# x cast by its load DMA and transposed by one DMA per 128x1024 tile, in a post-layernorm block with windowed attention

**Profile.** The page is one execution under the profiler, slowest core; times in us unless marked ns, Lnnn a source line. Parts: engine busy times, 40 slices in busy tenths (PEclk is TensorE's granted clock), DMA queues, the critical chain, the costliest instruction groups (busy, mean ns, idle before and its releaser), DMA issues.

```text
span 2374.2 us, 37168 instructions; the slowest of 8 cores (2352.8 to 2374.2 us)
## 1 busy us (share of the span) xinstructions
PE 1763.9 (74%) x12733; PEld 907.2 (38%) x12924; DVE 803.8 (34%) x1902; ACT 855.2 (36%) x1381; POOL 419.6 (18%) x297
## 2 busy tenths in 40 slices
PE   0117696878879697887879787887969787887965
PEld 0003344444444343444434343444434443444432
DVE  1112333434333333424333433434333343423332
ACT  2200414244342524334242424335252424334253
POOL 0010112112121212111031212211131211211111
PEclk9978788888979797888979788897879888887977
DMA  6521111102011111101111110101111110201000
GB/s 190 166 50 42 28 45 31 60 16 66 19 36 45 43 48 29 62 14 38 40 45 45 35 56 27 64 11 35 45 46 45 32 58 17 74 11 36 10 19 36
DMA packets 111294, 107.60 MB, mean 45 GB/s; under 512 B 89602, under 2 KB 89602, under 8 KB 111108
## 3 DMA queue, kind: packets, MB, share of 16 engines
q1 hardware_dynamic: 101892, 71.66, 10.6%
q0 software_dynamic: 9216, 33.56, 3.6%
HBM read 54.81 MB, written 33.55 MB: 37 GB/s over the span
## 4 chain that ended last, share of the span: by engine, by line
PE 62%; ACT 15%; DVE 9%; issue 6%; DMA 5%; SPq 2%; ACTq 1%; DVEq 0%; POOL 0%; POOLq 0%
PE p L394 12%; PE p L488 11%; PE p L649 10%; PE ps L649 10%; ACT ep L733 8%; PE ps L671 5%; PE p L671 5%; DVE y L454 4%; ACT aofm L544 3%; PE u L813 3%; PE ps L426 2%; ACT outb L581 2%; PE u L769 2%; DVE y L514 2%; SPq L605 2%
## 5 line engine op out<-in xcount | busy, mean ns | idle before, releaser
L712 PE MATMUL ps<-qfm,kfm 64*128 64x128 bf16 x1792 | 177.3, 253 | 222.2 <-ACT ep L733 218.8
L544 ACT ACTIVATE aofm<-y 128x1024 bf16<-128x1024 f32 x128 | 135.3, 1057 | 569.7 <-DVE y L454 412.7
L526 POOL DMA_DIRECT2D out<-outb x64 | 36.7, 573 | 1663.1 <-DVE x2fm L414 1610.9
L733 ACT ACTIVATE ep<-ps 128x512 bf16<-128x512 f32 x496 | 296.1, 597 | 83.3 <-PE ps L712 8.4
L488 PE MATMUL p<-wt,x2fm 128*128 128x512 bf16 x961 | 302.4, 484 | 8.8 <-issue 6.8
L394 PE MATMUL p<-wo,aofm 128*128 128x512 bf16 x960 | 287.3, 465 | 18.4 <-issue 18.3
L681 ACT CAST v_sb<-p 128x512 bf16<-128x512 f32 x64 | 37.5, 585 | 556.1 <-PE p L671 556.1
L712 PEld LDWEIGHTS ps<-qfm,kfm 64*128 64x128 bf16 x1792 | 109.2, 107 | 271.1 <-issue 266.3
L488 PEld LDWEIGHTS p<-wt,x2fm 128*128 128x128 bf16 x1024 | 119.0, 121 | 174.4 <-issue 120.1
L432 DVE CAST xr<-ps 32x128 bf16<-32x128 f32 x64 | 17.8, 279 | 494.4 <-PE ps L426 494.4
L394 PEld LDWEIGHTS p<-wo,aofm 128*128 128x128 bf16 x1024 | 113.9, 117 | 175.9 <-issue 114.4
(11 more groups left out here) (90 smaller groups left out, 2085.9 us busy)
## 6 DMA issues: line engine op xcount, KB each, us to landing
x_sb<-x SPq DMA_DIRECT2D x16, 2048.0 KB, 9.3
out<-outb POOLq DMA_DIRECT2D x64, 512.0 KB, 3.1
xfm<-xb SPq DMA_TRANSPOSE x512, 2.3
y<-Wq SPq DMA_DIRECT2D x8, 512.0 KB, 4.5
y<-Wk SPq DMA_DIRECT2D x8, 512.0 KB, 4.1
y<-Wv SPq DMA_DIRECT2D x8, 512.0 KB, 4.1
y<-Wo SPq DMA_DIRECT2D x8, 512.0 KB, 4.2
y<-Wf SPq DMA_DIRECT2D x8, 512.0 KB, 4.3
```

The lines of the kernel that those rows point to most:

```text
L544: tok = kb.emit("ac", lambda e: e.activation(aofm[:].rearrange("p c f -> p (c f)"), ybuf[:], AF.Square, accum_out=cols[:, C_VAR:C_VAR + 1] ...
L712: e.matmul(b[:, r:r + 128], ks, qs, start=True, stop=True))
L733: tok = kb.emit("ac", lambda e, b=bank, g=g: e.activation(ep[:, g, :], b[:], AF.Exp, scale=0.125), waits=bres.rd() + eres.wr(), inc="ac")
```

**Old kernel.**

| | before |
|---|---|
| median of 3 runs | 2363.27 us (2362.22 to 2363.33) |
| span of the profiled execution, slowest core (core 6) | 2374.2 us |
| spans of the other cores in it | 2352.8 to 2372.8 us |
| mean granted TensorE clock, core 6 | 0.847 |
| PE / ACT / DVE / POOL busy, share of the span | 74% / 36% / 34% / 18% |
| transposes of x: instructions, median duration on SyncE | 512, 1.233 us |
| DMA packets in all, HBM read | 111294, 54.81 MB |

**Computes.**

```python
def reference(x, Wq, bq, Wk, bk, Wv, bv, Wo, bo, W, b, V_r, C):   # x: (16, 4096, 1024) fp32
    def attn(x):                       # 16 heads of 64; windows of 128, each sees itself and the one before
        q, k, v = x @ Wq + bq, x @ Wk + bk, x @ Wv + bv
        out = local_attn(split(q), split(k), split(v))   # causal softmax, scale 64**-0.5
        return merge(out) @ Wo + bo
    def ffn(x):
        return x @ W.T + b + (x @ V_r) @ C.T             # rank 32 correction
    x = layernorm(x + attn(x))
    x = layernorm(x + ffn(x))
    return x
```

**Modification.**

`xb` is no longer cast on GpSimd out of `x_sb`: for every window a DMA issued from GpSimd reads 128x1024 of x from HBM a second time and writes it as bf16 (`x_sb` is still loaded, for the residual add). Each of the four bf16 loads has its own semaphore. And each 128x1024 tile is transposed by one DMA in place of eight.

```diff
@@ semaphores @@
-                          "dt0", "dt1")}
+                          "dt0", "dt1", "xc0", "xc1", "xc2", "xc3")}
@@ cast_xb @@
         def cast_xb(stc):
-            parc = stc % 2
             for w2 in range(STW):
                 xres = R[f"xb{w2}"]
-                tok = kb.emit("gp", lambda e, w2=w2, p_=parc:
-                              e.tensor_copy(out=xb[:, w2, :],
-                                            in_=x_sb[:, p_, w2, :]),
-                              waits=R[f"x{parc}"].rd() + xres.wr(), inc="gp")
-                R[f"x{parc}"].did_rd(tok)
+                row = (stc * STW + w2) * W
+                tok = kb.emit("gp", lambda e, w2=w2, r=row: e.dma_start(
+                    out=xb[:, w2, :], in_=x_h[r:r + W, :]),
+                    waits=xres.wr(), inc=f"xc{w2}", n=16)
                 xres.did_wr(tok)
-                xw = R["xfm"].wr() if w2 == 0 else []
-                for c in range(NCH):
-                    tok = kb.emit("sy", lambda e, w2=w2, c=c: e.dma_start_transpose(
-                        xfm[:, c, w2 * W:(w2 + 1) * W],
-                        xb[:, w2, c * 128:(c + 1) * 128]),
-                        waits=xres.rd() + xw, inc="dt0", n=16)
-                    xw = []
+                tok = kb.emit("sy", lambda e, w2=w2: e.dma_start_transpose(
+                    xfm[:, :, w2 * W:(w2 + 1) * W], xb[:, w2, :]),
+                    waits=xres.rd() + (R["xfm"].wr() if w2 == 0 else []),
+                    inc="dt0", n=16)
             batch_end = ("dt0", kb.cnt["dt0"])
```

More of the change, by code:

```diff
@@ L36, in __init__ @@
                     "di0": 0, "di1": 0, "dx0": 0, "dx1": 0, "dc": 0,
-                    "do0": 0, "do1": 0, "dt0": 0, "dt1": 0}
[2 rows of a table added]
         self.hwm = {}
```

**Outcome.** Run time went down by 1.5%.

| | before | after |
|---|---|---|
| median of 3 runs | 2363.27 us | 2327.09 us (2325.62 to 2328.22) |
| ratio | | 0.9847, 95% interval 0.9828 to 0.9866 |
| spans of the cores in the profiled execution | 2352.8 to 2374.2 us | 2317.3 to 2324.1 us |

Faster by 36.2 us, 1.5%. Cores 6 and 7 of the profiled execution before ran at a lower granted clock (0.847 against 0.852), so its core 4, undisturbed (2362.5 us), stands for it where whole spans are compared; the slowest core after is core 4 as well.

A forecast was written before the change was run, and what follows sets the result against it. The prediction took TensorE's 38.8 us wait for transposes at the start as the limit, TensorE being mostly busy later; 139 + 24 + 2.3 = 165 us gave some 27 us gained, forecasting 2338 us (2323 to 2354 us).

The forecast's parts named there:

- the gain lies at the start alone: Program start: TensorE's only wait for the transposed tile, 38.8 us; the 15 later stages have 17 us spare and gain nothing.
- GpSimd's cast, 5.36 us a stage, was hidden: Later stages: GpSimd's cast of 5.36 us a stage is hidden, so nothing is gained there.
- the first transpose starts 11 us earlier: First stage: bf16 loads let the first transpose start near 139 us, not at 150.18 us, gaining 11 us.
- one wide transpose takes near 6 us: SyncE's 128x1024 transpose: estimated near 6 us each, between eight small ones at 9.84 us and 3 us or less.
- the bound that the prediction had named for a fixed cost: SyncE's wide transpose: 3 us or less if a fixed cost of each instruction is most of the 1.23 us.
- the 24 us that the prediction added up: First stage: the time allowed for the four wide transposes, with each near 6 us.
- the lower of its two bounds: Program start: with transposes of 3 us or less, projections start when setup ends, near 155 to 157 us; 36 to 38 us gained.
- The sum's 27 us: Program start: 139 + 24 + 2.3 (landing) = 165 us for the first projection, a gain of some 27 us.
- the slower case: Wide transpose of 14.8 us: start 7 us later, 15 later stages each wait 5 us or more, near 2450 us; chance 0.08.
- the 5 us named: Each of the 15 later stages: a wait of 5 us or more if four wide transposes take 56 us.

**Why the prediction was right, and where its sum was off.**

Predicted were 2338 us (2323 to 2354 us), measured 2327.09 us. The main cause of the 36.2 us is that a DMA transpose costs SyncE about the same time whatever its width: 1.233 us for 128x128, 1.285 us for 128x1024 (medians). Four in place of 32 took the transposes off the one place where TensorE waited for them, the start of the program: from the end of the setup to the first projection it was 35.4 us before and 0.2 us after, on the mean of the cores. With the wide transposes alone these are 2.3 us, and the kernel gained 31.4 us; with the casting load alone 26.0 us, and it gained 8.7 us.

- *That the gain lies at the start alone, and that the 15 later stages give nothing.* Right. From the first to the last of the Wq projections it takes 2004.9 us before and 2003.0 us after; with the change in all stages but the first, 2003.8 us, and only 2.6 us gained in all. That GpSimd's cast, 5.36 us a stage, was hidden is part of this.
- *That the first transpose starts 11 us earlier, because the bf16 load waits neither for the fp32 load nor for the cast.* Right in kind, too large: 148.7 us before and 141.1 us after on the mean of the cores, 7.6 us. The estimate took the slowest core's 150.18 us, 1.5 us above the mean, and left out that the casting loads slow the setup's small loads: eight of them took SyncE 4.06 to 6.05 us to issue beside casting loads and 3.73 to 3.75 us before, and with the next eight that is 1.5 us on the mean. The setup's last transpose itself came 0.5 us later. With the casting load alone, the projections start 5.3 us earlier.
- *That one wide transpose takes near 6 us, between eight small ones (9.84 us) and mostly fixed cost (3 us or less).* This is the step that was off, the mis-sized term. The median is 1.285 us, well inside the bound that the prediction had named for a fixed cost. In the first stage, the only one where TensorE waited, the four took 12.13 us and not the 24 us that the prediction added up (10.6 to 13.1 us over the cores). The first two of them, 5.85 and 3.12 us, ran while the 2 MB fp32 load was in flight (142.28 to 152.08 us; the casting loads had landed by 142.01 us), and the other two took 1.25 and 1.23 us; with the wide transposes alone, which come after that load, the four took 5.72 us. Even so the last landed at 157.60 us, before the setup's last copy ended (159.90 us): the projections start at 160.42 us, where the prediction had 165 us. So the lower of its two bounds came true, the start at the end of the setup (named as 155 to 157 us, measured 157.4 us on the mean). The Trainium skill, page "DMA: Bandwidth & Descriptors", section "Rules for kernel authors", advises to coalesce small transfers since under 64 KB one pays mostly overhead; the trace agrees for the issue of transposes: 32 KB take SyncE 1.233 us and 256 KB 1.285 us.
- *What was not in the sum.* The end of the program: 8.6 us from the last store to the end before, 5.0 to 5.2 us after. GpSimd's closing drain, the last work of its program, takes 5.29 us before and 1.69 us after.
- *Small slips that bore on nothing.* The sum's 27 us would give 2336 us, not 2338 us. For the slower case, a wide transpose of 14.8 us, four are 59.2 us and not 56 us. Against the 60 us from the first transpose of a later stage to its first reader these and 2.3 us to landing leave a wait of 1.5 us; for the 5 us named the transposes would have to start later than before, which was not worked out. No run tests it.

The terms by the runs: 33.5 us at the start (190.9 to 157.4 us, mean of the cores) and 3.6 us at the end give 37.1 us, against 36.2 us measured; the prediction had 27 us and 0. Against the end of the setup the two halves of the change do not add up (33.1 and 9.4 us alone, 35.2 us together), because with both the start is bounded by the setup: after the whole change TensorE waits for a transpose on no core. That a wide transpose would be worse than eight small ones, the way to a slower kernel, did not happen anywhere: a first-stage tile held for 5.85 us was the worst.

**What to carry to other kernels.**

Count DMA transposes, not the bytes in them: as long as the issue of each costs the same, one wide transpose replaces eight small ones at a fraction of the time of the issuing queue, here four in 7.24 us for 32 in 42.78 us in a later stage. But this pays only where somebody waits for the tile; here that was once in 16 stages, and 15/16 of the saved issue time, some 35 us in each stage, bought nothing. Once such a wait is removed look for the next bound: here the setup's last copies ended 1.2 to 4.2 us after the last transpose had landed, so no faster transpose could gain more.

**What the runs showed of the hardware that was not expected.**

- The issue time of a DMA transpose on SyncE is nearly flat in its width (medians of 1.233 us for 128x128, 1.285 us for 128x1024), while its time to landing grows from 2.3 us to 3.2 us with the wide transposes alone, and to 4.4 us beside casting loads.
- Wide transposes issued while a 2 MB load was in flight occupied SyncE for longer: 5.85 and 3.12 us for the first two, on every core 4.2 to 5.9 and 3.0 to 3.3 us, and 1.23 to 1.35 us each on the same core where they came after that load had landed. That the load is the cause was not tried by itself. The four of a later stage, with the waits between them, took 7.2 us beside casting loads and 5.9 us without (core 4, medians of 15 stages).
- GpSimd's closing drain took 5.29 us when it had issued 64 DMAs, with or without the wide transposes, 1.53 us when it had issued 124, and 1.69 us when it had issued 128, with or without its casts. The reason stays open.
- A second reading of x by the casting loads (HBM read 54.81 to 88.36 MB) left the 15 later stages, taken together, as long as they were (2004.9 and 2003.0 us).
